# Four of five levels of matrix powers computed in the attention's tail, and routing weights carried as a column of the sorted rows

### Which function is being tuned?

```python
# layer 2: mixture
topv, topi = jax.lax.top_k(tokens @ router_w.T, 2)
w = jax.nn.softmax(topv, axis=-1)
gate = jnp.zeros((T, n_experts)).at[jnp.arange(T)[:, None], topi].add(w)
for e in range(n_experts):
    y = gelu(tokens @ w1[e].T) @ w2[e].T
    out = out + gate[:, e:e + 1] * y
# layer 3: state space, A is 256 x 16 x 16
u = conv1d(rmsnorm(layernorm(x)) @ Win + b_in) + conv_b
def step(hc, u_t):
    hc = einsum('bdr,drs->bds', hc, A) + u_t[:, :, None] * Bv[None]
    return hc, einsum('bds,ds->bd', hc, Cv)
y = scan(step)(u) @ Wout + b_out + x
```

### What does the change do?

Three things are moved. The weights of the two choices are computed for each chunk in the attention (one exponential on ScalarE, three small operations on VectorE ahead of the slots) and stand beside the address as column 129 of each row of the list, which grows from 129 to 130 values; the mixture reads both columns and scales a block's result by the weight while it evicts it, with two scaling operations instead of one copy. The state space no longer multiplies, it only adds the two results. The squares of the first four levels, 32 of 40 sets, are issued in the attention's tail, into the PSUM banks of `score` and `av`, with both copies of each set on ScalarE; the last chunk's turn, logits and count stand between sets 7 and 8, 9 and 10, and 16 and 17. The state space keeps 8 sets and goes through its chunks in steps of two turns instead of three.

```diff
+TAGGED = D + 2
+FILLED = 32
 # attention, ScalarE
+            def spread(j):
+                act.wait_ge(s["sort"], at(j, SORT_STEPS, SORT_STEPS))
+                act.activation(odds[:, :], apart[:, :], ACT.Exp).then_inc(s["sort_cols"], 1)
+            def power_kept(m):
+                k, q = divmod(m, NT)
+                n = 2 ** k
+                act.wait_ge(s["squared"], m + 1)
+                for table, bank in ((powers.b3, score), (powers.c3, av)):
+                    at_bank = m % 2 * 512
+                    last_side = act.activation(table[:, SETS[q], n:2 * n + HALF],
+                                               wide(bank[:, at_bank:at_bank + SET * (n + HALF)], SET), ACT.Copy)
+                last_side.then_inc(s["power"], 1)
...
-            rows_of(LAST)
-            sorted_columns(LAST)
-            act.wait_ge(s["sort"], at(LAST, SORT_STEPS, SORT_STEPS))
-            act.activation(sorting.w_b[:, :], sorting.apart[:, :], ACT.Exp).then_inc(s["decays"], 1)
+            spread(LAST - 1)
+            for m in range(FILLED):
+                if m == 6:
+                    rows_of(LAST)
+                if m == 8:
+                    sorted_columns(LAST)
+                if m == 16:
+                    spread(LAST)
+                power_kept(m)
 # attention, GpSimd
-                    pool.tensor_copy(rows4(copies[k])[:, :, D:ROW], ids[:, k * BATCH:(k + 1) * BATCH].unsqueeze(2)
+                pool.wait_ge(s["put"], at(j, PLACED, WEIGHED))
+                pool.sem_inc(front.held, 1)
+                for k in range(2):
+                    pool.tensor_copy(rows4(copies[k])[:, :, D:TAGGED], tag3[:, k * BATCH:(k + 1) * BATCH]
                                      ).then_inc(s["taken"], 1)
 # attention, TensorE
             counted(LAST - 1, proj[0])
-            pe.wait_ge(s["yT"], at(LAST, 4, PAIRS + 1))
-            rows_turned(LAST)
-            logits_of(LAST, proj[1])
-            pe.wait_ge(s["put"], at(LAST - 1, PLACED, SUMS_READ))
-            counted(LAST, proj[0])
+            def squares(m):
+                k, q = divmod(m, NT)
+                n = 2 ** k
+                if k:
+                    pe.wait_ge(s["power"], m - NT + 1)
+                if m >= 2:
+                    pe.wait_ge(s["power"], m - 1)
+                at_bank = m % 2 * 512
+                for left, right, bank in ((powers.c3, powers.b3, score), (powers.b3, powers.c3, av)):
+                    for k_, g in enumerate(range(SETS[q].start, SETS[q].stop)):
+                        for rows in ROWS:
+                            mm = pe.matmul(bank[rows, at_bank + k_ * (n + HALF):at_bank + (k_ + 1) * (n + HALF)],
+                                           left[rows, g, n:n + HALF], right[rows, g, 0:n + HALF], start=True, stop=True)
+                mm.then_inc(s["squared"], 1)
...
+            for m in range(FILLED):
+                if m == 8:
+                    pe.wait_ge(s["yT"], at(LAST, 4, PAIRS + 1))
+                    rows_turned(LAST)
+                if m == 10:
+                    logits_of(LAST, proj[1])
+                if m == 17:
+                    pe.wait_ge(s["put"], at(LAST - 1, PLACED, SUMS_READ))
+                    counted(LAST, proj[0])
+                squares(m)
 # attention, VectorE
+            def weights_of(j):
+                dve.wait_ge(s["sort_cols"], at(j, SORT_PARTS, SPREAD))
+                dve.wait_ge(s["taken"], at(j, 3, 1))
+                dve.sem_inc(front.held, 1)
+                dve.tensor_scalar(whole[:, :], odds[:, :], 1.0, None, ALU.add).then_inc(s["put"], 1)
+                after_put(j, 1)
+                dve.reciprocal(tag3[:, 0:BATCH, 1], whole[:, :]).then_inc(s["put"], 1)
+                after_put(j, 2)
+                dve.tensor_tensor(tag3[:, BATCH:, 1], tag3[:, 0:BATCH, 1], odds[:, :], ALU.mult).then_inc(s["put"], 1)
...
+            weights_of(LAST)
             placed(LAST, proj[0], last_slot)
 # mixture, VectorE
-                dve.tensor_copy(outs[q][:, :], outp[q % 2][:, 0:GROUP]).then_inc(s["outs"], 1)
+                for j in range(2):
+                    kept = dve.tensor_scalar(outs[q][:, j * P:(j + 1) * P], outp[q % 2][:, j * P:(j + 1) * P],
+                                             tag4[:, q, j, 1:2], None, ALU.mult)
+                kept.then_inc(s["outs"], 1)
 # state space
-        STEP, FIRST, STATED, SCALED = 3, 11, 6, 9
+        LEFT = LEVELS * NT - FILLED
+        STEP, FIRST = 2, 6
+        TURNS = max(LEFT, FIRST + STEP * (CHUNKS + 2))
...
             def mixed(c):
-                for k, weight in enumerate((sorting.w_a, sorting.w_b)):
-                    pool.tensor_tensor(wide(back[k][:, chunk]), wide(back[k][:, chunk]),
-                                       weight[:, tiles].unsqueeze(2).to_broadcast([P, BATCH, P]), ALU.mult
-                                       ).then_inc(s["mixed"], 1)
                 for k in range(2):
-                    pool.wait_ge(s["mixed"], 4 * c + 2 + k)
-                    pool.tensor_tensor(xs[:, chunk], xs[:, chunk], back[k][:, chunk], ALU.add).then_inc(s["mixed"], 1)
+                    if k:
+                        pool.wait_ge(s["added"], 2 * c + 1)
+                    pool.tensor_tensor(xs[:, chunk], xs[:, chunk], back[k][:, chunk], ALU.add).then_inc(s["added"], 1)
...
-            for k in range(LEVELS):
-                for q in range(NT):
-                    squares(k, q)
-                    i, part = step_at(NT * k + q)
-                    if 0 <= i < CHUNKS:
-                        if part == 0:
-                            columns(i)
-                        else:
-                            input_product(i, part - 1)
+            for m in range(TURNS):
+                if m < LEFT:
+                    squares(m)
+                i, part = step_at(m)
+                if part == 0 and 0 <= i < CHUNKS:
+                    columns(i)
+                if part == 0 and 0 < i <= CHUNKS:
+                    input_product(i - 1, 1)
+                if part == 1 and 0 <= i < CHUNKS:
+                    input_product(i, 0)
 # state space, VectorE, in the loop over TURNS
+                if part == 0 and -1 <= i < CHUNKS - 1:
+                    scaled_means(i + 1)
+                if part == 1 and -2 <= i < CHUNKS - 2:
+                    stated(i + 2)
+                if part == 0 and 1 < i <= CHUNKS + 1:
+                    convolved(i - 2, 2)
+                if part == 0 and 0 < i <= CHUNKS:
+                    convolved(i - 1, 0)
+                if part == 1 and 0 < i <= CHUNKS:
+                    convolved(i - 1, 1)
```

More of the change, by code:

```diff
@@ L150, in __init__ @@
     def __init__(self, S):
-        self.place, self.apart = S.sb("place", EXPERTS), S.sb("apart", TILES)
-        self.w_a, self.w_b = S.sb("w_a", TILES), S.sb("w_b", TILES)
+        self.place = S.sb("place", EXPERTS)
 class BlockTable:
@@ L167, in attention_phase @@
         S = Scope(nc, ctx, "attn")
-        xr, xrT = S.sb("xr", BATCH * ROW), S.sb("xrT", WIDE)
-        sent_rows = [S.sb(f"sent_rows{k}", BATCH * ROW) for k in range(2)]
-        ids, lane = S.sb("ids", CHOICES), S.sb("lane", 1)
+        xr, xrT = S.sb("xr", WIDE), S.sb("xrT", WIDE)
+        sent_rows = [S.sb(f"sent_rows{k}", BATCH * TAGGED) for k in range(2)]
+        tags, lane = S.sb("tags", 2 * CHOICES), S.sb("lane", 1)
+        apart, odds, whole = (S.sb(n, BATCH) for n in "apart odds whole".split())
+        vacant = S.sb("vacant", 4 * TAGGED)
         gain, shift = S.sb("gain", BATCH), S.sb("shift", BATCH)
@@ L314, in sorted_columns, with step @@
                 act.activation(xrT[:, :], turn[:, :], ACT.Copy).then_inc(s["sort_cols"], 1)
-            def step(i, p, last=False, sorts=True):
+            def spread(j):
[10 more added lines that the diff above has]
+                last_side.then_inc(s["power"], 1)
+            def step(i, p, last=False, sorts=True, weighs=True):
                 if not last:
@@ L326, in step @@
                     sorted_columns(i - 1)
+                if p == 0 and weighs:
+                    spread(i - 2)
             token_columns(0)
@@ L398, in rows_kept @@
                 pool.sem_inc(front.held, 1)
-                pool.tensor_scalar(ids[:, :], ids[:, :], float(P), None, ALU.add).then_inc(s["taken"], 1)
+                pool.tensor_scalar(ids, ids, float(P), None, ALU.add).then_inc(s["taken"], 1)
             def sent_off(j, which, copies=sent_rows, slots=slot):
@@ L407, in sent_off @@
                     pool.indirect_dma_start(sorted_rows, bass.IndirectOffsetOnAxis(slots[:, n:n + 1], 0),
-                                            copies[k][:, b * ROW:(b + 1) * ROW], None,
+                                            copies[k][:, b * TAGGED:(b + 1) * TAGGED], None,
                                             bounds_check=EXPERTS * REGION - 1, oob_is_err=False).then_inc(s["sorted"], 16)
@@ L901, in _ @@
             moments(LAST)
+            weights_of(LAST - 1)
             placed(LAST - 1, proj[0])
```

(89 more changed lines are left out.)

116 lines of the change are left out of this document (61 added, 55 removed).

### What does the profiler show before the change?

How to read it: one execution, slowest core, us unless ns; L and a number is a source line. 1 busy time by engine, 2 the same in 40 slices (tenths; PEclk the granted TensorE clock), 3 DMA queues, 4 the chain that set the end, 5 groups by cost and what they waited for, 6 DMA issues and landing times. The chain is left out here.

```text
span 1168.3 us, 24591 instructions
## 1 busy us (share of the span) xinstructions
PE 926.1 (79%) x8764; PEld 777.4 (67%) x8764; DVE 546.3 (47%) x1568; ACT 441.1 (38%) x934; POOL 498.9 (43%) x515
## 2 busy tenths in 40 slices
PE   4999998999997336777367789999779357999990
PEld 2787876777776325666365479998756235999990
DVE  5665555545645423333258865553766001322225
ACT  5544424434331013333126656333244102444441
POOL 3244334334344425555488300137034763455554
PEclk9999989999998559787779989999989656999996
DMA  8668300000000012222050010000030210222235
GB/s 247 219 236 307 154 12 14 5 18 7 12 20 19 21 51 78 72 73 66 21 146 2 2 22 1 4 3 1 22 162 23 70 44 30 70 74 73 68 96 144
DMA packets 78551, 79.07 MB, mean 68 GB/s; under 512 B 14433, under 2 KB 62308, under 8 KB 77953
## 3 DMA queue, kind: packets, MB, share of 16 engines
q1 hardware_dynamic: 67376, 59.51, 16.5%
q0 software_dynamic: 9216, 16.81, 4.3%
q10 hardware_dynamic: 1872, 1.58, 0.5%
HBM read 32.41 MB, written 47.60 MB: 68 GB/s over the span
## 5 line engine op out<-in xcount | busy, mean ns | idle before, releaser
L417 POOL TENSOR_TENSOR attn_qd<-attn_qT,attn_qpow 128x512 f32<-128x512 f32 x32 | 54.4, 1700 | 172.1 <-DVE attn_qT L706 172.1
L1273 POOL DMA_INDIRECT results<-routed_outs,routed_target x80 | 83.3, 1041 | 88.5 <-DVE routed_outs L1583 59.1
L1004 POOL DMA_INDIRECT mixed<-moe_outs,moe_target x80 | 77.8, 973 | 81.2 <-DVE moe_outs L1105 62.2
L1431 ACT ACTIVATE routed_hT<-routed_hid,routed_B 128x256 f32<-128x256 f32 x160 | 65.7, 471 | 81.1 <-PE routed_hid L1354 79.0
L1258 POOL DMA_INDIRECT queue_in<-routed_XN,routed_slot x64 | 64.0, 1000 | 47.4 <-DVE routed_slot L1526 22.3
L1366 PE MATMUL routed_outp<-routed_W,routed_hT 128*128 128x128 f32 x640 | 77.8, 275 | 0.0
L1354 PE MATMUL routed_hid<-routed_cols,routed_W 128*128 128x256 f32 x320 | 75.8, 380 | 0.5 <-DVE routed_cols L1574 0.5
L1366 PEld LDWEIGHTS routed_outp<-routed_W,routed_hT 128*128 128x128 f32 x640 | 74.7, 192 | 0.1
L1040 PE MATMUL moe_hid<-moe_cols,moe_w 128*128 128x256 f32 x164 | 51.8, 445 | 22.2 <-DVE moe_cols L1097 16.9
L575 PE MATMUL attn_av<-attn_v,attn_a 128*128 128x65 f32 x512 | 64.2, 280 | 4.8 <-DVE attn_a L717 4.1
L575 PEld LDWEIGHTS attn_av<-attn_v,attn_a 128*128 128x128 f32 x512 | 61.9, 197 | 7.5 <-DVE attn_a L717 6.5
(11 more groups left out here) (330 smaller groups left out, 2269.4 us busy)
## 6 DMA issues: line engine op xcount, KB each, us to landing
sorted_rows<-attn_empty SPq DMA_DIRECT2D x8, 2064.0 KB, 9.1
moe_rows<-sorted_rows SPq DMA_DIRECT2D x44, 129.0 KB
queue_in<-attn_empty SPq DMA_DIRECT2D x8, 645.0 KB, 6.9
routed_rows<-queue_in SPq DMA_DIRECT2D x40, 129.0 KB
results<-attn_zero SPq DMA_DIRECT2D x8, 512.0 KB, 7.8
ssm_turn_buf<-mixed SPq DMA_DIRECT2D x16, 256.0 KB, 3.8
routed_W<-m1w SPq DMA_DIRECT2D x2, 2048.0 KB, 10.7
xs<-x SPq DMA_DIRECT2D x8, 256.0 KB, 4.3
```

Source lines behind the costliest of these rows:

```text
L417: pool.tensor_tensor(wide(of_pair(qd, p)), wide(of_pair(qT, p)), qpow[:, p * P:(p + 1) * P].unsqueeze(1).to_broadcast([P, BATCH, P]), ALU. ...
L1004: pool.indirect_dma_start(results, bass.IndirectOffsetOnAxis(target[:, n:n + 1], 0), outs[q][:, j * P:(j + 1) * P], None, bounds_check=2 * ...
L1273: pool.indirect_dma_start(results, bass.IndirectOffsetOnAxis(target[:, n:n + 1], 0), outs[t % KEPT_BACK][:, j * P:(j + 1) * P], None, boun ...
L1431: last = act.activation(hT[t % 2][:, m * GROUP:(m + 1) * GROUP], banks[q % 4][:, (m % 2) * GROUP:(m % 2 + 1) * GROUP], ACT.Silu, bias=B1[: ...
```

### What were the times without the change?

| | |
|---|---|
| median of 3 runs | 1176.55 us (1174.08 to 1178.87) |
| the profiled execution's own time | 1170.15 us |
| its span | 1168.3 us, mean granted clock 0.892 |
| TensorE busy | 926.1 us (79%) |
| VectorE, ScalarE, GpSimd busy | 546.3, 441.1, 498.9 us |
| attention: the count of the second-last chunk ends | 386.05 us |
| attention until the last scatter is issued | about 416.6 us |
| mixture's first copy | 424.64 us |
| state space's first square | 583.72 us |

### What happened to the run time?

Slower: a run takes 1.4% more time than it did.

| | before | after |
|---|---|---|
| median, same chips | 1169.62 us (1166.12 to 1178.87, 10 runs) | 1186.44 us (1179.62 to 1195.11, 10 runs) |
| ratio | 1 | 1.0138 [1.0094, 1.0182] |
| profiled execution, its span | 1170.15 us, 1168.3 us | 1188.48 us, 1186.6 us |
| mean granted clock | 0.892 | 0.886 |
| TensorE, VectorE, ScalarE, GpSimd busy | 926.1, 546.3, 441.1, 498.9 us | 937.9, 540.3, 453.8, 480.2 us |

The changed kernel is slower by 1.4%, about 17 us. "Last residual sum" is the VectorE operation that adds the last chunk's attention output to the residual; "tail" runs from there to the mixture's first copy of weights on ScalarE; the state space is counted until VectorE starts on the first expanded block, behind which the phase is the same in both.

What follows compares the result with a forecast made beforehand. It took a chain to set the attention's end and GpSimd, then VectorE, to limit the state space's chunks. Costs 9 + 2 + 1, 1 for a colder clock, less 18 gained: -5 us, 1171.5 us, range 1158 to 1185.

Steps and rivals of the forecast that it cites:

- the cost of the tail: Attention's end: squares at 1.1 us a set around the last chunk's chain move the count to about 410; cost 9 us.
- The strongest way to be wrong: Attention's tail: TensorE stays slow, 1.75 us a set, count near 420, phase 20 us later, 1183 us; no separate chance.
- Weights in the attention: Attention's steps: three small operations added for the weights, cost 1 us.
- Mixture: Mixture: scaling results while evicting adds a little VectorE work in a loop of 40 blocks, cost 2 us.
- State space: State space: fewer GpSimd multiplies, an earlier first chunk and an end without squares, gain 18 us before a colder clock.
- The first power: Start of the state space: first chunk starts 4 us earlier, without four multiplications of 1.04 us.
- The chunks: State space: GpSimd paces, VectorE takes over as limit; 6.9 us a chunk where the mean was 8.2, gain 9 us.
- The end without squares: End of the state space: with the squares gone from there, 5 us saved.

### Why was the prediction wrong?

The forecast was 1171.5 us within 1158 to 1185, 5 us faster than the median of 1176.55 known then: 13 us of costs, 9 of them in the attention's tail, against 18 us gained in the state space. Over ten runs the kernel before took 1169.62 us and the changed one 1186.44, 17 us slower. The gain came near the forecast in its sum; the costs did not. The step that failed is the cost of the tail: the squares were priced as if they ran there at the pace that they have in the state space.

**The main cause: in the tail, squares that run while a row of GpSimd's scatters is in flight soon hardly advance.** The forecast took 1.1 us a set throughout, put the last count near 410 and the cost of the tail at 9 us. The count came at 421.58, and the tail grew from 38.9 to 59.4 us, 20.5 us where 9 were forecast. The windows of the changed kernel (columns: window, length, busy time and instructions of PE, PEld, DVE, ACT, POOL, granted clock, DMA share, GB/s):

```profile
391.90:402.10 10.20, 9.35 (x293) 9.07 (x294) 4.93 (x27) 7.24 (x21) 4.77 (x8) 1.00 0.04 11
402.10:410.00 7.90, 3.10 (x39) 2.03 (x35) 0.00 (x0) 0.40 (x2) 6.34 (x7) 0.80 0.16 53
412.30:416.70 4.40, 4.40 (x79) 4.38 (x81) 2.37 (x12) 1.16 (x4) 0.00 (x0) 0.50 0.00 0
417.40:427.40 10.00, 10.00 (x300) 9.66 (x296) 4.40 (x21) 5.75 (x18) 1.84 (x5) 1.00 0.02 5
428.00:437.70 9.70, 4.15 (x32) 2.54 (x32) 1.74 (x8) 0.34 (x2) 6.00 (x7) 0.64 0.15 49
```

In the first and fourth window, which have scatters only in their last 2.7 and 1.6 us, TensorE gets through 293 and 300 matmuls in 10 us. In the second and the last, where GpSimd's column shows the scatters and the rate of DMA rises to some 50 GB/s, it gets through 39 and 32 in 8 to 10 us. What a stall looks like in the timeline of the changed kernel:

```profile
399.44 1.11 POOL L442 DMA_INDIRECT sorted_rows<-attn_sent_rows,attn_slot  x1 [1.56 <-DVE attn_slot L910]
...
401.64 0.63 PE L722 MATMUL attn_av<-powers_XC,powers_XB 64*64 64x66 f32 x16
...
403.05 0.35 PE L722 MATMUL attn_score<-powers_XB,powers_XC 64*64 64x66 f32 x4 [0.40 <-issue]
...
403.81 0.34 PE L722 MATMUL attn_score<-powers_XB,powers_XC 64*64 64x66 f32 x4 [0.41 <-issue]
...
408.14 0.48 PE L722 MATMUL attn_av<-powers_XC,powers_XB 64*64 64x66 f32 x3 [1.07 <-issue]
...
408.50 0.97 POOL L442 DMA_INDIRECT sorted_rows<-attn_sent_rows,attn_slot  x1 [0.31 <-issue]
409.60 0.39 ACT L334 ACTIVATE powers_XB<-attn_score 128x264 f32<-128x264 f32 x1 [7.61 <-remote]
...
426.71 0.81 PE L722 MATMUL attn_av<-powers_XC,powers_XB 64*64 64x68 f32 x16
...
437.36 0.40 ACT L334 ACTIVATE powers_XB<-attn_score 128x272 f32<-128x272 f32 x1 [9.49 <-remote]
...
449.38 0.41 ACT L334 ACTIVATE powers_XC<-attn_av 128x288 f32<-128x288 f32 x1
```

Eight scatters go out from 399.44 to 409.47 and eight more from 425.81 to 435.82. From some 3 us behind the first scatter of each row, matmuls start in bursts of some four, 0.7 to 1.5 us from one burst to the next; between them TensorE waits for "issue", that is for nothing that the profile shows. One set takes 8 us where it took about 1. ScalarE stalls too, and not for want of finished matmuls: the sets that it copies at 409.60 and 437.36 had their last blocks at 401.64 and 426.71, which ended at about 402.3 and 427.5, and the copies come after 7.61 and 9.49 us of idling that the profile puts down to "remote", a wait whose releaser it does not show. The first stall stands between the last chunk's turn and its logits, since two sets were put there, and so delays the count; the second keeps the squares back until 449.4, and the mixture's first copy follows at 450.98, although the last scatter was issued at 434.85.

Two runs show that it takes both squares and scatters. With GpSimd made to wait for all 32 sets before the last sixteen scatters, the same sets and the last chunk's chain took 36.3 us at a granted clock of 1.00, TensorE waited 0.2 us for "issue" in the squares, and the count came 19.6 us behind the last residual sum, where it came 30.0 us behind it in the changed kernel and 16.2 in the kernel before. With only eight sets, done as those scatters started, the tail took 39.2 us and the kernel's ratio was 1.001 [0.998, 1.004]. Sized from these: residual sum to count took 19.6 us in the run without scatters beside the squares, and count to mixture 22.7 with the weights alone changed, together 42.3 against 38.9 in the kernel before. So of the 20.5 us about 3.5 are the longer order, which the forecast had put at 9, and about 17 are the stalls: 10 ahead of the count and 7 behind it. That split is an estimate from three executions; the stalls themselves are seen.

Not all work beside the scatters stalls. In the run with eight sets the last chunk's eight matmuls for the logits took 1.06 us at 404.40, between scatters, and in the kernel before 69 matmuls ran in 6.78 us from 363.82, beside scatters, before only 3 came in the next 3.25 us.

**It could have been seen before.** The kernel before has such waits beside its scatters all along, on ScalarE and VectorE. Its waits from 110 to 380 us (engine and line, what it waited for: us in all, times, longest):

```profile
ACT attn_kd L300 <- remote: 35.5, 8, 4.8
DVE attn_state L712 <- remote: 28.4, 9, 5.1
DVE attn_yT L725 <- remote: 6.8, 1, 6.8
```

The last of them ends at 375.47, behind eight scatters that GpSimd issued from 363.82 to 373.85. The forecast called TensorE nearly idle in the tail and priced the squares by rows from the state space, where no scatter runs.

**The clock was not it.** The strongest way to be wrong was said to be a TensorE that stays at its slow clock, with the count near 420 and the phase 20 us later. Those times came nearly true, by another mechanism: the first squares ran at 1.00, the clock fell only with the first stall (0.80 on average from 402.1 to 410.0, then 0.50, the lower level, from 412.3 to 416.7), and the run without scatters beside the squares kept 1.00. The lower clock behind the first stall cost some 2 of the 10 us ahead of the count: the seven sets between logits and count took 9.2 us, against 7.1 in that run. Nor was it the amount of data in flight: in the kernel before, 151 matmuls of squares ran in 4.20 us while plain transfers moved 217 GB/s, against some 50 in the stalls:

```profile
589.53:593.73 4.20, 4.20 (x151) 4.20 (x149) 2.08 (x7) 1.64 (x5) 4.04 (x5) 1.00 0.75 217
```

Nor was it the written-out code alone: with the sets' matmuls in a loop of two sets, which squares the first level only, the stalls stayed, the tail at 60.5 us. What inside the chip is slow, the supply of instructions or the signals between engines, no run separates. The Trainium skill, on its page "Runtime: NRT & Kernel Launch", section "Instruction fetch mechanics", says that each engine fetches its instructions by a DMA queue of its own, in blocks of 16 KiB, at a cost that is "mostly hidden". The changed kernel's trace has an instruction queue with 57 packets in 0.93 MB, 16.3 KB each, which agrees with the size of a block; a second one has 29 packets in 0.24 MB, 8.3 KB each. Whether the stalls come from these queues no run here shows.

**Weights in the attention: forecast 1 us, measured 6 to 10.** The last residual sum came at 379.8, 381.7 and 385.7 in the three traces without weights in the list and between 389.3 and 395.4 in the five with them; the means, 382.4 and 391.9, are 9.5 apart. A part of it is seen in VectorE's timeline of the changed kernel:

```profile
315.40 0.16 DVE L880 TENSOR_SCALAR attn_whole<-attn_odds 128x4 f32<-128x4 f32 x1
...
315.71 0.18 DVE L882 RECIPROCAL attn_tags<-attn_whole 128x4 f32<-128x4 f32 x1
...
316.03 0.17 DVE L884 TENSOR_TENSOR attn_tags<-attn_tags,attn_odds 128x4 f32<-128x4 f32 x1
316.18 0.22 DVE L890 TENSOR_TENSOR_SCAN attn_incl<-attn_restart,attn_stp 128x32 f32<-128x32 f32 x1
```

The three operations wait for one another ahead of the slots, 0.78 us in each chunk, and the chunks lie 47.9 us apart where they lay 46.2 apart; the forecast had counted a total for the loop, not a delay in each of its turns. These rows do not show where the rest of the 1.7 us comes from; the last residual sums of the three traces without weights already differ by 5.9 us among themselves. With the weights alone changed, the kernel took 1177.45 us, ratio 1.0058 [1.0027, 1.0090].

**Mixture: forecast 2 us, measured 2.5,** but two traces of the unchanged kernel differ by 3.1 there, so the term is neither shown nor refuted.

**State space: forecast 18 us gained, measured 20.5 in the two traces first compared and 16.4 against the other trace of the kernel before.** The sum held by luck: its parts did not, with too much forecast in the chunks and too little at the end. The first power comes 3.8 us earlier (4 were forecast). The chunks gained 2.1 us where 9 were forecast. The forecast took GpSimd for the engine that paces them, but in the late chunks VectorE was the busier one already in the kernel before, 27.42 of 27.83 us against GpSimd's 24.58. Three late chunks before and three after (columns as above):

```profile
619.82:647.65 27.83, 19.99 (x340) 13.23 (x336) 27.42 (x67) 17.36 (x36) 24.58 (x18) 1.00 0.01 2
```

```profile
642.21:670.10 27.89, 13.92 (x26) 5.87 (x25) 23.79 (x58) 15.01 (x27) 16.16 (x12) 0.62 0.00 0
```

The late chunks stay 9.3 us apart: GpSimd, rid of its multiplications, waits for VectorE's variances, and VectorE waits in turn for GpSimd's powers of them, as the waits of the changed kernel from 622 to 680 us show:

```profile
POOL norm_both L1865 <- DVE norm_wide_var L2224: 23.2, 8, 5.1
```

```profile
DVE ssm_away L2230 <- POOL norm_rstd L114: 10.4, 7, 2.1
```

The end without squares gained 14.6 us against the first trace of the kernel before and 10.3 against the other, where 5 were forecast. Neither part does this alone: to the first expanded block the phase took 121.7 and 117.6 us before, 113.7 with the weights alone, 114.5 with the squares alone and 101.2 with both. With the squares alone the end fell from 50.8 to 37.4 us, but the chunks grew from 57.2 to 63.5; with the weights alone the chunks took 54.6 us and the end 47.8. Why the squares alone lengthen the chunks no run shows.

**The routed layer, whose code is the same, took 334.7 us where it took 324.8, and no term spoke of it.** Its shared expert's matmuls run beside GpSimd's scatters too, and wait for "issue". The waits of the kernel before, of the kernel before in the second trace, and of the changed kernel:

```profile
PE routed_outp L1323 <- issue: 28.0, 26, 2.5
PE routed_hid L1314 <- issue: 11.2, 13, 2.5
```

```profile
PE routed_outp L1323 <- issue: 38.7, 36, 2.4
PE routed_hid L1314 <- issue: 7.9, 7, 2.4
```

```profile
PE routed_outp L1396 <- issue: 45.3, 39, 2.9
PE routed_hid L1387 <- issue: 8.0, 6, 2.4
```

Both lines together come to 39.2 and 46.6 us in two executions of the same code, with 324.8 and 329.1 us for the layer, and to 53.3 us in the changed kernel with 334.7. So about half of the difference is within what executions of one kernel show. That the three kernels with 32 squares in the tail and weights in the list all have 334.1 to 334.7 us stays unexplained.

So in the two traces, whose spans differ by 18.3 us, the change is a tail longer by 20.5 us, mostly stalls beside scatters, 5.9 us in the attention's chunks, 2.5 us in the mixture and 9.9 us in the routed layer, less 20.5 us in the state space. The squares alone, moved without the weights, gave 1191.18 us, ratio 1.0163 [1.0127, 1.0199].

### What carries over to other kernels?

Idle time of an engine is only worth what it can do in it: before work is moved there, look for the same kind of work beside the same transfers elsewhere in the profile, and price it from there, not from a quiet stretch. Waits put down to "remote" or "issue" next to a run of indirect scatters are the sign; here eight sets of squares that ended as the scatters started were free, and the sets that met the stall took 8 and 10 us each. And two moves that meet in one loop need not add up: the state space gained 8.0 us by the weights alone, 7.2 by the squares alone and 20.5 by both, where two executions of the kernel before differ by 4.1.

### What did the runs show of the hardware?

- While GpSimd's indirect scatters of 128 rows (1.28 us apart, 0.97 us each) were in flight, TensorE passed 39 matmuls in 7.9 us and 32 in 9.7 us; with the scatters held back until the squares were done, 1041 in 36.3 us. The matmuls came in bursts of about four, with waits for which the profile shows no cause, and the stall set in some 3 us behind the first scatter of a row.
- ScalarE stood idle for 7.61 and 9.49 us at the same time, although the matmuls of the sets that it was to copy had ended at about 402.3 and 427.5; the wait ends within 2 us of the last scatter's end (409.60 behind 409.47, 437.36 behind 435.82).
- A loop of two sets on TensorE stalled in the same way as the written-out code, 9.50 us on ScalarE.
- Plain transfers at 217 GB/s did not stall squares of the same kind, in the state space of the kernel before: 151 matmuls in 4.20 us at a granted clock of 1.00.
